# Causal part of a linear attention by chunks of 64 tokens instead of 128, with stacked values and a state per chunk

**Profiler page.** One profiled execution on the slowest core, in us unless ns is written; L12 is line 12 of the kernel. 1 busy time (PEld: TensorE's weight loads), 2 busy tenths in 40 slices (PEclk: granted clock), 3 DMA queues, 4 the chain that ended last, 5 costly groups with the idle time before them and its releaser, 6 DMA issues.

```text
span 838.6 us, 23209 instructions
## 1 busy us (share of the span) xinstructions
PE 790.8 (94%) x9188; PEld 709.0 (85%) x9188; DVE 587.2 (70%) x1461; ACT 386.9 (46%) x928; POOL 370.1 (44%) x401
## 2 busy tenths in 40 slices
PE   8999999999999999999978999999999999999950
PEld 7888888888888888888767999898999999999950
DVE  3578878879788887978887447645565456655875
ACT  4544645545554554645442336433444344433661
POOL 4453184563827547283584651232333232224530
PEclk9999999999999999999999999999999999999985
DMA  9932221232302223221507144632455313427489
GB/s 318 348 98 77 77 94 61 85 102 86 122 27 97 86 99 108 77 76 57 185 25 206 52 71 124 173 70 52 102 135 121 52 20 94 123 25 222 114 225 311
DMA packets 86377, 96.37 MB, mean 115 GB/s; under 512 B 7071, under 2 KB 82117, under 8 KB 86289
## 3 DMA queue, kind: packets, MB, share of 16 engines
q1 hardware_dynamic: 70656, 77.48, 28.6%
q0 software_dynamic: 15360, 17.35, 11.3%
q10 hardware_dynamic: 272, 0.26, 0.1%
HBM read 51.91 MB, written 52.04 MB: 124 GB/s over the span
## 4 chain that ended last, share of the span: by engine, by line
PE 81%; ACT 6%; DVE 4%; DMA 4%; issue 3%; POOL 2%; POOLq 0%; DVEq 0%; ACTq 0%
PE bS L1017 8%; PE bY L1047 6%; PE bS L952 6%; PE bS L954 6%; PE bS L953 6%; PE bQ L953 5%; PE bQ L954 5%; PE bQ L952 5%; PE bV L952 4%; PE bY L952 3%; PE bY L953 3%; PE bY L954 3%; PE bV L953 3%; PE bV L954 3%; PE bY L1038 3%
## 5 line engine op out<-in xcount | busy, mean ns | idle before, releaser
L610 POOL DMA_INDIRECT sums<-y,to x64 | 109.7, 1714 | 213.0 <-ACT y L816 165.8
L1316 DVE TENSOR_TENSOR s_sb<-bS,cmask 128x1024 f32<-128x1024 f32 x128 | 150.3, 1215 | 6.0 <-PE bS L1017 4.8
L543 POOL DMA_INDIRECT slots<-x1g,idx_g x128 | 126.4, 988 | 40.1 <-issue 34.8
L952 PE MATMUL bS<-inT_hi,w_lo 128*128 128x512 f32 (+1 forms) x320 | 112.6, 352 | 2.5 <-ACT hid L864 1.9
L954 PE MATMUL bS<-inT_hi,w_hi 128*128 128x512 f32 (+1 forms) x320 | 111.4, 348 | 0.0
L953 PE MATMUL bS<-inT_lo,w_hi 128*128 128x512 f32 (+1 forms) x320 | 111.3, 348 | 0.0
L808 ACT ACTIVATE hid<-bS 128x512 f32<-128x512 f32 x96 | 57.5, 599 | 73.1 <-PE bS L954 71.2
L952 PE MATMUL bY<-w_hi,hid_lo 128*128 128x256 f32 x256 | 75.1, 293 | 5.0 <-DVE hid_lo L1530 4.4
L1479 DVE TENSOR_TENSOR w_lo<-w_raw,w_hi 128x512 fp32r<-128x512 f32 x52 | 34.4, 689 | 61.7 <-ACT w_hi L798 61.7
L1017 PE MATMUL bS<-q_exp,kT 32*128 32x256 f32 x1024 | 73.4, 400 | 1.5 <-ACT kT L708 1.2
L954 PE MATMUL bY<-w_hi,hid_hi 128*128 128x256 f32 x256 | 73.0, 285 | 0.0
(11 more groups left out here) (187 smaller groups left out, 2138.6 us busy)
## 6 DMA issues: line engine op xcount, KB each, us to landing
slots<-rows SPq DMA_DIRECT2D x16, 544.0 KB, 9.5
x_sb<-in_L_attn_X SPq DMA_DIRECT2D x16, 512.0 KB, 4.0
w_raw<-in_L_ffn_wi SPq DMA_DIRECT2D x8, 1024.0 KB, 6.9
w_raw<-in_L_ffn_wo SPq DMA_DIRECT2D x8, 1024.0 KB, 5.7
sums<-x1g SPq DMA_DIRECT2D x16, 512.0 KB, 3.0
xin<-in_L_attn_X SPq DMA_DIRECT2D x15, 512.0 KB, 5.7
rows<-slots SPq DMA_DIRECT2D x14, 544.0 KB, 4.6
x<-sums SPq DMA_DIRECT2D x5, 1024.0 KB, 6.1
```

Source lines behind the costliest of these rows:

```text
L543: pool.indirect_dma_start(slots, bass.IndirectOffsetOnAxis(ap=idx_g[:, j:j + 1], axis=0), x1g[:, half * TPS + t, :], None, bounds_check=la ...
L610: pool.indirect_dma_start(sums, bass.IndirectOffsetOnAxis(ap=to[n % 2][:, j:j + 1], axis=0), y[n % 2][:, j, :], None, compute_op=ALU.add). ...
L952: pe.matmul(o, w_lo, y_hi, start=first, stop=False)
L1316: dve.tensor_tensor(s_sb[r % 2][:, 2 * half:2 * half + 2, :, :, :].rearrange("p i h j q -> p (i h j) q"), bS[half][:, :, :].rearrange("p i ...
```

**Timings so far.**

- median of 3 executions: 840.03 us (839.91 to 843.67)
- profiled execution: 840.35 us, span 838.6 us
- TensorE matmul busy: 790.8 us, 94%, x9188
- VectorE busy: 587.2 us, 70%, x1461
- ScalarE busy: 386.9 us, 46%, x928
- GpSimd busy: 370.1 us, 44%, x401
- mean granted clock: 0.978

**Task.**

```python
def _L0_attn_ref(X, Wq, Wk, Wv, Wo):          # X [16, 512, 256], H = 16 heads, d = 16
    Q, K, V = ((X @ W).reshape(Bv, Lv, H, d) for W in (Wq, Wk, Wv))
    W = jnp.cumsum(jnp.einsum('blhd,blhe->blhde', K, V), axis=1)
    Y = jnp.einsum('blhd,blhde->blhe', Q, W).reshape(Bv, Lv, Dv)
    return Y @ Wo
...
x = _layernorm(x + _L0_attn_ref(x, Wq, Wk, Wv, Wo))
x = _layernorm(x + _L0_ffn_ref(x, w_router, wi, wo))   # 8 experts, top 2, capacity 128, groups of 1024
```

**Change tried.** Scores are computed for 64 queries against the 64 keys of the same chunk only, and the two heads of a pair write PSUM partitions 0 to 63 and 64 to 127. Values are needed with both heads stacked on the partitions; ScalarE writes them to `v_own`, and four DMAs for each tile bring them to `v_two`. The state is kept for each chunk: `past` multiplies each chunk's queries with a state of its own, and keys times values are computed one slot earlier, for two chunks. The mask is one VectorE operation. The low part of the transposed input moves from GpSimd to VectorE, and indirect stores and loads are issued in other slots. Shortened to its core:

```diff
+CH = P // 2
+CHUNKS = P // CH
...
-        s_sb = [att.sb(f"s_sb{i}", [P, 4, KD, 2, P]) for i in range(2)]
+        s_sb = [att.sb(f"s_sb{i}", [P, 4, KD * CHUNKS, CH]) for i in range(2)]
         cmask = att.sb("cmask", [P, P])
+        chunk_mask = att.sb("chunk_mask", [P, CH])
...
-        v_pad = [att.sb(f"v_pad{i}", [P, HEADS // 2, 4, HD]) for i in range(RING)]
-        kv_sb, kv_sum, kv_none = (att.sb(name, [P, KD, 32]) for name in ("kv_sb", "kv_sum", "kv_none"))
-        state = [att.sb(f"state{i}", [P, KD, P]) for i in range(2)]
+        v_own = [att.sb(f"v_own{i}", [P, CHUNKS, 2 * OWN]) for i in range(2)]
+        v_two = [att.sb(f"v_two{i}", [P, CHUNKS, D]) for i in range(RING)]
+        kv_sb = att.sb("kv_sb", [P, KD, CHUNKS, 32])
+        kv_sum, kv_none = [att.sb(f"kv_sum{i}", [P, KD, 32]) for i in range(2)], att.sb("kv_none", [P, KD, 32])
+        state_first = [att.sb(f"state_first{i}", [P, KD, P]) for i in range(2)]
+        state_second = att.sb("state_second", [P, KD, P])
...
+        def stack_values(n, r):
+            sp.wait_ge(v_done, n + 1)
+            for c in range(CHUNKS):
+                for j in range(2):
+                    sp.dma_start(v_two[r][CH * j:CH * (j + 1), c, :],
+                                 v_own[r % 2][CH * c:CH * (c + 1), c, D * j:D * (j + 1)]).then_inc(v_ld[r], 16)
...
+            stack_values(TPG * g + 2, 2)
+            if first(g):
+                clear(0, 2)
+            else:
                 load_x(SPG * g + 1, 1)
-                keep_x1(SPG * g - 1, 1)
+            stack_values(TPG * g + 3, 3)
+            if first(g):
+                clear(2, 4)
+            else:
+                keep_x1(SPG * g - 2, 0)
+            stack_values(TPG * g + 4, 0)
...
+        def spread_state(state, total):
+            pool.tensor_tensor(state[:, :, :].rearrange("p h (i d) -> p h i d", i=4),
+                               total[:, :, :].unsqueeze(2).broadcast_to([P, KD, 4, 32]),
+                               hmask[:, :, :].rearrange("p (i j) d -> p i (j d)", j=2).unsqueeze(1).broadcast_to([P, KD, 4, 32]),
+                               ALU.mult).then_inc(st_done, 1)
         def keep_state(s, t):
-            n = (TPS - 1) * s + t
-            pool.wait_ge(kv_out, n + 1)
-            if t == 0:
-                pool.tensor_tensor(kv_sum[:, :, :], kv_sb[:, :, :], kv_none[:, :, :], ALU.add).then_inc(kv_added, 1)
-            else:
-                pool.tensor_tensor(kv_sum[:, :, :], kv_sum[:, :, :], kv_sb[:, :, :], ALU.add).then_inc(kv_added, 1)
-            pool.wait_ge(kv_added, n + 1)
-            pool.tensor_tensor(state[t % 2][:, :, :].rearrange("p h (i d) -> p h i d", i=4),
-                           kv_sum[:, :, :].unsqueeze(2).broadcast_to([P, KD, 4, 32]),
-                           hmask[:, :, :].rearrange("p (i j) d -> p i (j d)", j=2).unsqueeze(1).broadcast_to([P, KD, 4, 32]),
-                           ALU.mult).then_inc(st_done, 1)
-        def x_lo(pair, i):
-            pool.wait_ge(xhi, pair + 1)
-            pool.tensor_tensor(xT_lo[i][:, :, :], xT[:, :, :], f32(xT_hi[i][:, :, :]), ALU.subtract).then_inc(xlo, 1)
-        x_lo(1, 1)
+            at = (CHUNKS * TPS - 1) * s + CHUNKS * t
+            pool.wait_ge(kv_out, TPS * s + t + 1)
+            pool.tensor_tensor(kv_sum[0][:, :, :], (kv_none if t == 0 else kv_sum[1])[:, :, :], kv_sb[:, :, 0, :],
+                               ALU.add).then_inc(kv_added, 1)
+            pool.wait_ge(kv_added, at + 1)
+            spread_state(state_second, kv_sum[0])
+            if t < TPS - 1:
+                pool.tensor_tensor(kv_sum[1][:, :, :], kv_sum[0][:, :, :], kv_sb[:, :, 1, :], ALU.add).then_inc(kv_added, 1)
+                pool.wait_ge(kv_added, at + 2)
+                spread_state(state_first[(t + 1) % 2], kv_sum[1])
...
-                    if t > 0:
-                        keep_state(SPG * g + p, t - 1)
-                    if t % 2 == 1 and not (isinstance(g, int) and g == G - 1 and p == 1):
-                        x_lo(TPG // 2 * g + (TPS * p + t + 3) // 2, (t + 3) // 2 % 2)
+                    keep_state(SPG * g + p, t)
...
-                            scatter(g - 1, 0, range(0, 3))
-                        if t == 2:
-                            scatter(g - 1, 0, range(3, 8))
-                        if t == 3:
-                            scatter(g - 1, 1, range(0, 3))
-                    elif t == 0 and not (isinstance(g, int) and g == 1):
-                        scatter(g - 2, 1, range(3, 8))
+                        scatter(g - 1, 0, range(3 * t - 3, min(3 * t, 8)))
+                    elif p == 0 and t < 3 and not (isinstance(g, int) and g == 1):
+                        scatter(g - 2, 1, range(3 * t, min(3 * t + 3, 8)))
...
-        scatter(G - 2, 1, range(3, 8))
+        scatter(G - 2, 1, range(0, 6))
         for f in CAST_FIRST:
             pool.wait_ge(gelu_done, f + 3)
             pool.tensor_copy(hid_hi[:, f, :], hid[f % 2][:, :]).then_inc(pool_cast, 1)
+        scatter(G - 2, 1, range(6, 8))
...
-            act.activation(xT_hi[i][:, :, :].rearrange(flat), bQ[:, :], ACT.Copy)
-            if not first(pair):
-                act.wait_ge(xlo, pair)
-            act.activation(xT[:, :, :].rearrange(flat), bQ[:, :], ACT.Copy).then_inc(xhi, 1)
+            act.activation(xT_hi[i][:, :, :].rearrange(flat), bQ[:, :], ACT.Copy).then_inc(xhi, 1)
...
-            act.activation(v_pad[r][:, :, ::3, :],
-                           bV[:, 0:D].rearrange("p (a b c) -> p a b c", b=2, c=HD), ACT.Copy)
+            if not (isinstance(n, int) and n < 2):
+                act.wait_ge(v_ld[(r - 2) % RING], 16 * (n - 2 - (r - 2) % RING) + 64)
+            for c in range(CHUNKS):
+                half = slice(CH * c, CH * (c + 1))
+                own = v_own[r % 2][half, c, :].rearrange("p (j x) -> p j x", x=OWN)[:, :, 0:D]
+                act.activation(own.rearrange("p j (a e) -> p a j e", e=2 * HD)[:, :, :, 0:HD],
+                               bV[half, 0:D].rearrange("p (a b c) -> p a b c", b=2, c=HD), ACT.Copy)
...
-            act.wait_ge(y_ps, TPS * s + t + 1)
-            if not (first(s) and t == 0):
-                act.wait_ge(kv_added, (TPS - 1) * s + t)
-            act.activation(kv_sb[:, :, :].rearrange("p h d -> p (h d)"), bY[:, D:D + KD * 32], ACT.Copy).then_inc(kv_out, 1)
...
-                pe.wait_ge(s_done, 2 * n)
+                pe.wait_ge(s_done, n)
+            for h in range(KD):
+                for c in range(CHUNKS):
+                    at = n % 2 * P + c * CH
+                    for i in range(4):
+                        strip = slice(32 * i, 32 * i + 32)
+                        for j in range(2):
+                            ins = pe.matmul(bS_all[CH * j:CH * (j + 1), i, (CHUNKS * h + c) * CH:(CHUNKS * h + c + 1) * CH],
+                                            kT[strip, h, c * CH:(c + 1) * CH], q_exp[strip, h, j, at:at + CH],
+                                            start=True, stop=True)
+            ins.then_inc(s_ps, 1)
+        def keys_values(n):
             for h in range(KD):
                 for i in range(4):
-                    strip = slice(32 * i, 32 * i + 32)
-                    ins = pe.matmul(bS[i // 2][:, i % 2, h * D:(h + 1) * D], kT[strip, h, :],
-                                    q_exp[strip, h, :, n % 2 * P:(n % 2 + 1) * P], start=True, stop=True)
-            ins.then_inc(s_ps, 1)
-        def keys_values(n):
-            for h in range(KD):
-                for i in range(4):
-                    strip = slice(32 * i, 32 * i + 32)
-                    pe.matmul(bY[strip, D + h * 32:D + (h + 1) * 32].rearrange("p (b c) -> p b c", c=HD),
-                              k_nat[n % RING][:, h * P + 32 * i:h * P + 32 * i + 32],
-                              v_pad[n % RING][:, 4 * h + i, ::3, :], start=True, stop=True, skip_group_check=True)
+                    strip, pair = slice(32 * i, 32 * i + 32), 4 * h + i
+                    own = v_own[n % 2][:, :, :].rearrange("p c (j x) -> p c j x", x=OWN)
+                    at = D + h * CHUNKS * 32
+                    ins = pe.matmul(bY[strip, at:at + CHUNKS * 32].rearrange("p (b c d) -> p b c d", b=CHUNKS, d=HD),
+                                    k_nat[n % RING][:, h * P + 32 * i:h * P + 32 * i + 32],
+                                    own[:, :, :, 32 * pair:32 * pair + HD], start=True, stop=True, skip_group_check=True)
+            if n == 0:
+                ins.then_inc(kv_first, 1)
         def past(n):
-            pe.wait_ge(st_done, (TPS - 1) * (n // TPS) + n % TPS)
-            for h in range(KD):
-                for i in range(4):
-                    strip = slice(32 * i, 32 * i + 32)
-                    pe.matmul(bY[strip, h * P:(h + 1) * P], state[(n % TPS - 1) % 2][:, h, strip],
-                              qT[n // 2 % 2][:, h, n % 2 * P:(n % 2 + 1) * P], start=(h == 0), stop=False, skip_group_check=True)
```

(159 more changed lines are left out.)

**After the run.** The kernel now needs 4.4% more time.

The kernel with the change takes 878.18 us (median of 4, 875.96 to 880.49) against 839.97 us before: ratio 1.0442, 95% interval 1.0407 to 1.0477. It is 38 us slower.

The account below looks back on a forecast made before the run. TensorE was taken to bound the attention: 0.35 + 0.03 - 0.13 - 0.07 = 0.18 us saved a tile, times 64 about 11 us, less 1 us given away, predicts 830 us, range 814 to 864.

Parts of the forecast that it names:

- Bound of the stretch: In the attention: TensorE is the limit, busy 79.39 of 80 us, with VectorE at 66.75 and ScalarE at 41.21.
- Work of the four steps: Keys times values, past, values and scores on TensorE, 2.64 us a slot before: net saving 0.18 us a tile.
- the floor of an instruction: TensorE matmuls in the attention: each issued instruction takes at least 16 ns, read from the smallest, 32-column matmuls.
- an instruction costs its issue and nothing else: TensorE in the attention: smaller matmuls counted at 16 ns each, giving values 0.52 us and scores 1.04 us.
- the other side: Scores: loading 64 weight columns makes each pair take 30 ns, scores 1.9 us, kernel 885 us; slower by over 0.5%: 0.30.
- The copies landed in time: Value copies by DMA in the attention: they have two slots, some 12 us, to land.
- GpSimd had its slack: GpSimd in the attention: spreads and indirect stores about fill a 6.2 us slot, with slack before past needs the state.
- the passage to the experts: Where attention passes to the experts: 1 us lost, as GpSimd has six indirect stores before its casts, not five.

**Why the prediction was wrong.**

The prediction said 830 us, 10 us less than before; the kernel took 878.18 us, 38 us more.

**Bound of the stretch: right before, not after.** It said that TensorE bounds the attention. Before, TensorE was busy 79.4 of 80 us there. After, it was busy 69.8 to 73.0 of 80, and VectorE at most 59.9: the attention is bound by no engine's work.

**Work of the four steps: right in direction, too small.** It took 16 ns as the floor of an instruction, from the smallest matmuls before (16 in 0.26 us), and had the change save 0.18 us a tile. That is no floor: a piece of the chain of waits goes from end to end, and from their first start to that of the next step the same 16 matmuls took 0.15 us, 9 ns each.

```profile
205.98 0.33 PE L1027 MATMUL bY<-v_pad,k_nat 128*32 128x32 f32 x16
206.13 0.62 PE L1038 MATMUL bY<-qT,state 128*32 128x128 f32 x16
```

After, 64 score instructions took 0.84 us when nothing held them up (13 ns each), and 32 of values 0.45 us in the chain. For a mean tile scores save 0.23 us and values 0.42, keys times values cost 0.17 more (0.36 for every tile against 0.26 for three in four) and past 0.06 more: 0.42 us saved a tile, 27 us in all, where the prediction had 11.

**The step that failed: that an instruction costs its issue and nothing else.** The sum had no term for how instructions reach TensorE. The change makes 13,540 matmuls of 9,188, and as many weight loads. They come by DMA in packets of 16 KB, 102 of them where there were 68. Keys times values, past, values and scores now follow each other as 144 matmuls and 144 weight loads, which take 2.1 us when nothing holds them up; before, 80 and 80 took 2.64 us. A packet is on its way for 1.2 us, and TensorE went on another 1.1 to 1.6 us after the landing of one that it lacked, 2.3 us or more together. So TensorE ran dry, most often in the middle of the scores: 29 gaps over 0.25 us, 32.3 us in all. They lie where one stretch of 256 instructions ends and the next begins. From the start of the last instruction before such a place to the start of the first behind it, all steps over 0.12 us come to 40.9 us in the attention, where the kernel before had 0.8 us; these are the stops. They are the main cause of the slower kernel.

Three things show it. The gaps keep to one place: with all of TensorE's instructions counted in order of their starts, each of the 29 lies after 193 instructions and a whole number of times 256. Over the kernel after, four variants of it, and the kernel before with its matmuls cut smaller, 128 of the 133 gaps over 0.25 us that the waits call "issue" lie at this place, and hardly a gap that ends with another engine does (1 of 115). With the scores moved away from the other three steps, the instructions the same in number and form, the kernel took 857.6 us and the stops fell to 27.3 us; with half the score instructions it took 839.7 us and they fell to 15.8 us. And with all value copies but the first few left out, the kernel took 893.2 us with 49.0 us of stops, so it is not the traffic of the copies. The Trainium skill, "Runtime: NRT & Kernel Launch", section "Instruction fetch mechanics", says that instructions are refilled in blocks of 16 KiB, 256 instructions, by a DMA queue that the sequencer drives; by that, the trace agrees, with packets of 16 KB and gaps that lie whole multiples of 256 instructions apart. It also says that the fetch is hidden because the engine dispatches slower than the refill; here the measurement decides otherwise, with 32.3 us of gaps.

What is not shown is what sets a packet out. In the kernel after, the packets that TensorE then lacked set out 0.1 to 5.5 us after it had begun the 256 instructions before; in the attention of before no packet set out more than 2.7 us after. So density is part of the cause, and the late start of some packets is another part, whose reason stays open.

**The clock, also left out.** Behind gaps of TensorE the granted clock fell to 1.2 GHz for 20.5 us of the attention; before, none of it was at that level. At half speed that is about 10 us lost. Without the copies it was 41.0 us at the lower level, some 10 us more lost; with 8 us more in stops this is why that kernel was slower still.

**ScalarE, left out.** The values are copied out of PSUM by two operations of 64 partitions at 379 ns each, where one of 128 partitions took 389 ns: half the partitions cost the same time. In 26 of the 64 slots TensorE then waits, mostly 0.33 us, before it projects the output, 8.8 us in all. With the two made one the kernel took 869.8 us, 8.4 us less.

**What the other side was to be: wrong too.** The prediction named as the strongest way to a slower kernel that each score instruction takes 30 ns, for 885 us. They took 13 ns when nothing held them up. The time came near that number by another way, and that is luck.

**The rest held.** The copies landed in time: no row of TensorE's waits names them. GpSimd had its slack: it was busy for 35 to 48 of 80 us, well short of the nearly full slot that it was given, and TensorE's only wait for a state was one of 1.8 us at the start. What lies behind the last tile took 0.8 us longer (38.0 us of span less 37.2 at the last tile), where 1 was given for the passage to the experts.

The sum, in us of TensorE from the first to the last copy of y (the output of the attention, one copy a tile), each step taken from its start to the start of the next. The four steps are keys times values, past, values and scores; a wait for another engine and a lower clock count to the step in which they fall.

| kernel | length | stops | the four steps | the rest |
|---|---|---|---|---|
| before | 393.8 | 0.8 | 158.7 | 234.2 |
| after | 431.9 | 40.9 | 142.7 | 248.3 |
| after, half the score instructions | 394.8 | 15.8 | 132.0 | 246.9 |
| after, no value copies | 445.3 | 49.0 | 138.4 | 257.8 |
| after, one value copy on ScalarE | 426.7 | 43.9 | 143.3 | 239.5 |
| after, scores apart | 413.5 | 27.3 | 144.3 | 241.8 |
| before, smaller matmuls | 430.1 | 18.6 | 175.1 | 236.3 |

The attention is 38 us longer: 40 us more in stops, 14 us more in the rest, most of it ScalarE's wait and the clock, and 16 us saved in the four steps, less than the 27 of undisturbed ones: part of the time at the lower clock and the wait of 1.8 us fall there too, and the remainder is not split further. Each line is read from one execution. The number of instructions alone, at the same arithmetic, gave 18 us of stops; moving the scores alone took 14 us of the stops away. The kernel before with smaller matmuls took 874.9 us, but half of its loss was of another kind: its four steps took 16 us more of their own, as smaller matmuls take longer in all for the same arithmetic.

**What to carry to other kernels.**

Before cutting matmuls into smaller ones, count the instructions of the densest run as well as their columns, and compare the time of that run with what the profile shows for an instruction packet from its start until the engine goes on. If a step must have many small instructions, put it between steps with few and long ones. A gap that the waits call "issue", in the middle of a run of equal instructions, is to be held against the instruction queue before any other engine is blamed: count the engine's instructions from one such gap to the next; counts that are all multiples of one number, 256 here, point to the supply. And a copy split by partitions pays in full for each half.

**What was not expected of the hardware.**

Matmuls of 32 rows, 64 columns of weights and 64 moving columns went at 13 ns each (64 in 0.84 us) when nothing held them up. TensorE resumed 1.1 to 1.6 us after the packet that it lacked had landed, and not at once; of the gaps over 0.25 us that the waits call "issue", 128 of 133 in six kernels lay at the same place of 256 instructions. Leaving 15.8 MB of copies out made the kernel 15 us slower and put twice as much of the attention at 1.2 GHz (41.0 us against 20.5); what delayed its packets there is open.
